# The first projection rewritten: values kept in SBUF, queries and keys stored as two parts, the norm ahead of the angles

**Profiler page.** How to read it: one execution, slowest core, us unless ns; L and a number is a source line. 1 busy time by engine, 2 the same in 40 slices (tenths; PEclk the granted TensorE clock), 3 DMA queues, 4 the chain that set the end, 5 groups by cost and what they waited for, 6 DMA issues and landing times. The chain is left out here.

```text
span 1150.4 us, 19173 instructions
## 1 busy us (share of the span) xinstructions
PE 953.4 (83%) x5518; PEld 705.7 (61%) x5518; DVE 692.2 (60%) x2030; ACT 533.4 (46%) x1340; POOL 486.8 (42%) x616
## 2 busy tenths in 40 slices
PE   4785789999799999679999999979972769999564
PEld 2443455565566666467777666668851669999441
DVE  7754457677396979567777777605347634333137
ACT  1225678778242424357787777612330035554220
POOL 5001256354678788712133223430001654445454
PEclk9798999999899999859999999989995589999675
DMA  5666874542668677888886777475618134447244
GB/s 178 225 244 188 240 235 138 164 129 76 215 221 299 220 258 278 303 218 226 217 202 191 201 202 196 123 178 163 193 47 273 34 110 136 135 132 137 89 119 123
DMA packets 167479, 208.64 MB, mean 181 GB/s; under 512 B 24498, under 2 KB 109265, under 8 KB 167378
## 3 DMA queue, kind: packets, MB, share of 16 engines
q1 hardware_dynamic: 155618, 183.77, 52.1%
q0 software_dynamic: 6048, 16.52, 6.1%
q10 hardware_dynamic: 5712, 7.13, 2.1%
HBM read 121.37 MB, written 85.85 MB: 180 GB/s over the span
## 5 line engine op out<-in xcount | busy, mean ns | idle before, releaser
L957 DVE CUSTOM_DVE_ANT_0 a_sm<-a_sc,keep_mask_qk 128x512 f32<-128x512 f32 (+3 forms) x256 | 118.4, 482 | 62.8 <-PE a_sc L873 60.1
L690 DVE CUSTOM_DVE_ANT_0 rope_x<-a_sc,keep_mask_qk 128x512 bf16<-128x512 f32 (+3 forms) x256 | 112.0, 487 | 68.7 <-PE a_sc L584 62.0
L945 ACT ACTIVATE a_probs<-a_sm,a_neg 128x512 f32<-128x512 f32 (+3 forms) x256 | 140.1, 551 | 10.3 <-DVE a_neg L957 10.3
L872 PE MATMUL a_sc<-a_ka,a_qa 128*128 128x512 f32 (+3 forms) x256 | 97.9, 383 | 23.2 <-POOL a_ka L854 15.3
L854 POOL CAST a_ka<-a_ka 64x512 fp32r<-64x512 f32 x64 | 38.9, 608 | 176.8 <-DMA a_qa<-qs 176.2
L1248 POOL TENSOR_TENSOR rope_rot<-rope_wqkv 128x512 f32<-128x512 f32 x64 | 94.3, 1491 | 32.0 <-DVE rope_wqkv L1313 32.0
L1804 POOL DMA_INDIRECT ex_y<-an,keep_ids x78 | 74.2, 951 | 74.9 <-PE ex_tb L1843 65.0
L878 PE MATMUL a_tp<-keep_ident,a_probs 128*128 128x128 f32 x640 | 105.1, 281 | 0.0
L1918 DVE COPY ex_w<-keep_w 128x514 f32 x78 | 33.7, 432 | 108.2 <-ACT ex_hid L1888 89.0
L1852 PE MATMUL ex_hb<-ex_xT,ex_w 128*128 128x128 f32 x624 | 87.1, 285 | 10.2 <-issue 5.2
L1863 PE MATMUL ex_yb<-keep_o_w,ex_hid 128*128 x312 | 83.8, 393 | 13.2 <-issue 7.1
(11 more groups left out here) (262 smaller groups left out, 2124.7 us busy)
## 6 DMA issues: line engine op xcount, KB each, us to landing
a_qa<-qs SPq DMA_DIRECT2D x128, 128.0 KB
ks<-rope_rot SPq DMA_DIRECT2D x56, 256.0 KB, 3.1
qs<-rope_rot SPq DMA_DIRECT2D x56, 256.0 KB, 2.6
ye<-ex_ysb SPq DMA_DIRECT2D x78, 128.0 KB
qs<-rope_qm SPq DMA_DIRECT2D x32, 256.0 KB, 2.6
vs<-rope_vout SPq DMA_DIRECT2D x16, 512.0 KB, 3.3
ks<-rope_qm SPq DMA_DIRECT2D x32, 256.0 KB, 3.5
a_ka<-ks SPq DMA_DIRECT2D x64, 128.0 KB
```

Source lines behind the costliest of these rows:

```text
L690: return dve.tensor_tensor_reduce(out=junk[:, JUNK[qb]:JUNK[qb] + n], in0=src, in1=c.mask_qk[:, S - n:S], scale=1.0, scalar=-3e38, op0=ALU ...
L872: pe.matmul(out[:, 0:n], qa[:, sl, P * qb:n], ka[:, sl, 0:n], start=True, stop=False)
L945: act.activation(probs[:, h % PR, rows(qb)], sm[:, h % SM, rows(qb)], ACT.Exp, bias=neg[:, h % 2, qb:qb + 1], scale=-1.0, accum_out=sums[: ...
L957: return dve.tensor_tensor_reduce(out=sm[:, h % SM, rows(qb)], in0=src[:, 0:n], in1=c.mask_qk[:, S - n:S], scale=-1.0, scalar=3e38, op0=AL ...
```

**Starting point.**

- median of three runs: 1159.53 us
- profiled execution: 1152.12 us
- its span, first to last instruction: 1150.4 us
- busy share of the span: PE, DVE, ACT, POOL: 83%, 60%, 46%, 42%
- first projection, up to the first load of the attention: 0 to 95.19 us
- first attention, up to the first load of the second projection: 95.19 to 293.97 us

**Reference program.**

```python
def _layernorm(x, axis=-1, eps=1e-05):
    m, v = jnp.mean(x, axis=axis, keepdims=True), jnp.var(x, axis=axis, keepdims=True)
    return (x - m) / jnp.sqrt(v + eps)

def _L0_xattn_ref(query, key, value, wq, bq, wk, bk, wv, bv, wo, bo):   # H, Dh = 16, 16
    q, k, v = query @ wq + bq, key @ wk + bk, value @ wv + bv           # each to (B, H, S, Dh)
    scores = jnp.einsum('bhqd,bhkd->bhqk', q, k) / jnp.sqrt(jnp.float32(Dh))
    scores = jnp.where(causal, scores, -jnp.inf)
    out = jnp.einsum('bhqk,bhkd->bhqd', jax.nn.softmax(scores, axis=-1), v)
    return out.transpose(0, 2, 1, 3).reshape(B, S, D) @ wo + bo

x = x + _L0_xattn_ref(_layernorm(x), ctx, ctx, ...)
x = x + _L0_ffn_ref(_layernorm(x), ...)     # its rotary tables: cos and sin of positions * theta
```

**Patch.** The block that made the identities is gone; its instructions now stand at the start of `project1`. Queries and keys are each stored as two parts, high and low, once: two stores for a unit instead of three. The scores multiply all four combinations, so the contraction has 4 x 16 = 64 rows instead of 48. A head is loaded by four DMAs: the queries with each row repeated (a broadcast in the source), the keys twice, into rows 0 to 31 and 32 to 63, and the row of zeros. The values are not stored and loaded: VectorE writes them into `c.v1`, 17 columns a head (16 values, one column of ones), where they stay, and TensorE reads 32 columns from each head's start. In `project1` VectorE takes the moments of batch 0 first and those of batch b + 1 ahead of the splits of batch b; ScalarE now makes the normalised x (into a tile of its own) and copies the turned x; x of batch b + 1 is turned at the end of batch b; the angles come in three pieces, one in each of the batches 0 to 2, the sine tables after batch 2; each weight has its own semaphore, and all loads of x and of the context are issued at once. GpSimd's fills are cut into smaller pieces.

```diff
-SP1 = 3 * D1
+SP1 = 4 * D1
+VROW = H * (D1 + 1)
...
@@ project1, gpsimd
-            pool.iota(count[:, :], pattern=[[1, S]], base=0, channel_multiplier=0).then_inc(counted, 1)
-            pool.memset(c.vout[:, :], 1.0).then_inc(ones_set, 1)
-            pool.wait_ge(ones_set, 1)
-            pool.memset(c.qm1[:, :, :].bitcast(F32), 0.0).then_inc(c.rows1, 1)
-            pool.memset(c.km1[:, :, :].bitcast(F32), 0.0).then_inc(c.rows1, 1)
...
+            pool.memset(c.ident[:, :], 0.0).then_inc(filled, 1)
+            pool.memset(c.mask_qk[:, :], 0.0).then_inc(filled, 1)
...
+            for b in range(B):
+                pool.memset(c.v1[:, SB * VROW * b:SB * VROW * (b + 1) + (P if b == B - 1 else 0)], 1.0).then_inc(ones_set, 1)
...
+            for rows in (c.qm1, c.km1):
+                for i in range(0, 8, 2):
+                    pool.memset(rows[P // 2:P, i:i + 2, :].bitcast(F32), 0.0).then_inc(rows_zero, 1)
...
@@ project1, sync
-                    sp.wait_ge(w_in, 16 * 6)
...
-                dst = (t["qs1"] if is_q else t["ks1"])[2 * b + m]
-                for n, src in enumerate((high, low, high) if is_q else (high, high, low)):
-                    sp.dma_start(dst[n], src[:, u % 4, :].bitcast(F32)).then_inc(stack_out[u % 4], 16)
-                if not is_q:
-                    n = 2 * b + m
-                    sp.wait_ge(v_full, 2 * (n + 1))
-                    for j in range(2):
...
+                stack = (t["qs1"] if is_q else t["ks1"])[8 * (2 * b + m):8 * (2 * b + m) + 8]
+                for part in range(2):
+                    dst = stack[:, part, :, :] if is_q else stack[:, :, part, :]
+                    sp.dma_start(dst, c.rot[:, u % 4, part, :]).then_inc(c.stack_out[u % 4], 16)
...
@@ project1, scalar
+            def turned_x(b):
+                for k in range(DC):
+                    n = DC * b + k
+                    act.wait_ge(x_turned, n + 1)
+                    act.activation(xT[:, k, S * b:S * b + S], tb[2 + n % 2][:, :], ACT.Copy).then_inc(x_copied, 1)
...
+            def normed(b):
+                act.wait_ge(norm_step, 3 * b + 3)
+                if b >= 2:
+                    act.wait_ge(x_turned, DC * (b - 1))
+                for i in range(SB):
+                    n = SB * b + i
+                    act.activation(xl[:, b % 2, i, :], x[:, n, :], ACT.Identity, bias=rstd[:, 3, n:n + 1],
+                                   scale=rstd[:, 2, n:n + 1]).then_inc(xl_ready, 1)
             turned_ctx(0)
             root(0)
+            normed(0)
...
             for b in range(B):
                 unit(4 * b)
                 unit(4 * b + 1)
                 if b + 1 < B:
+                    root(b + 1)
+                    if b == 0:
+                        turned_x(0)
+                    normed(b + 1)
                     turned_ctx(b + 1)
-                    root(b + 1)
                 unit(4 * b + 2)
                 unit(4 * b + 3)
-            for n, table in enumerate((c.sin, c.cos)):
-                act.wait_ge(reduced, n + 1)
-                act.activation(table[:, :], turn[:, n, :], ACT.Sin).then_inc(sine, 1)
+                if b + 1 < B:
+                    turned_x(b + 1)
+                if b == B - 2:
+                    for n, table in enumerate((c.sin, c.cos)):
...
@@ project1, tensor (order of one batch)
                 unit(4 * b, wk, cT)
                 unit(4 * b + 1, wk, cT)
                 values(2 * b)
+                if b == 0:
+                    turned_x(0)
                 values(2 * b + 1)
                 if b + 1 < B:
-                    turn(ctx_in, tb[0:2], b + 1, c_copied, c_turned)
-                pe.wait_ge(xl_ready, SB * (b + 1))
-                turn(xl, tb[2:4], b, x_copied, x_turned)
+                    turned_ctx(b + 1)
...
                 unit(4 * b + 2, wq, xT)
                 unit(4 * b + 3, wq, xT)
+                if b + 1 < B:
+                    turned_x(b + 1)
...
@@ project1, vector
+            moments(0)
+            inverse(0)
             for b in range(B):
+                if b + 1 < B:
+                    moments(b + 1)
                 parts(4 * b)
+                if b + 1 < B:
+                    inverse(b + 1)
                 parts(4 * b + 1)
-                for k in range(DC):
-                    n = DC * b + k
-                    dve.wait_ge(x_turned, n + 1)
-                    dve.tensor_copy(xT[:, k, S * b:S * b + S], tb[2 + n % 2][:, :]).then_inc(x_copied, 1)
-                if b + 1 < B:
-                    norm(b + 1)
+                values(2 * b)
+                values(2 * b + 1)
+                if b < 3:
+                    angles(b)
                 parts(4 * b + 2)
                 parts(4 * b + 3)
...
@@ attention1, sync
-                    cols = slice(D1 * r, D1 * r + D1)
-                    sp.dma_start(qm[0:SP1, r, :].bitcast(F32), interleaved(t["qs1"][h // 8][:, cols, :])).then_inc(loaded[r], 16)
-                    sp.dma_start(km[0:SP1, r, :].bitcast(F32), interleaved(t["ks1"][h // 8][:, cols, :])).then_inc(loaded[r], 16)
-                    sp.dma_start(qm[KR:KR + 1, r, :].bitcast(F32), zero[:, :]).then_inc(loaded[r], 16)
-            def load_values(n):
-                ge(sp, pv_done, 4 * (n - 2) + 4)
-                src = t["vs1"][n].rearrange("(kb p) d -> p kb d", p=P)
-                sp.dma_start(vals[:, n % 2, :, :, :].rearrange("p kb h d -> p kb (h d)"), src).then_inc(v_loaded[n % 2], 16)
+                    q = t["qs1"][h].rearrange("a d (o n) -> (a d) o n", o=1).to_broadcast([2 * D1, 2, S])
+                    k = t["ks1"][h].rearrange("d a n -> (d a) n")
+                    sp.dma_start(qm[0:SP1, r, :].bitcast(F32), q).then_inc(loaded[r], 16)
+                    for half in range(2):
+                        sp.dma_start(km[2 * D1 * half:2 * D1 * half + 2 * D1, r, :].bitcast(F32), k).then_inc(loaded[r], 16)
+                    sp.dma_start(qm[KR:KR + 1, r, :].bitcast(F32), zero).then_inc(loaded[r], 16)
...
@@ attention1, tensor
-                    mm = pe.matmul(ob[32 * hq:32 * hq + 32, P * kb:S], vals[:, n % 2, kb, hq, :],
+                    v = VROW * (SB * (n // SB) + kb) + (D1 + 1) * (4 * (n % SB) + hq)
+                    mm = pe.matmul(ob[32 * hq:32 * hq + 32, P * kb:S], c.v1[:, v:v + 32],
```

More of the change, by code:

```diff
@@ L74, in interleaved @@
     return x.rearrange("t d n -> d t n")
[L77 to L102, removed]
 def project1(nc, c, t):
@@ L124, in project1 @@
         c_in = [a.sem(f"c_in{b}") for b in range(B)]
[L125 to L134, removed]
+        wk_in, wv_in, wq_in, theta_in = (a.sem(n) for n in ("wk_in", "wv_in", "wq_in", "theta_in"))
+        filled, shaped, ones_set, rows_zero, counted = (a.sem(n) for n in ("filled", "shaped", "ones_set", "rows_zero", "counted"))
+        stat_done, norm_step, sq_done, xl_ready = (a.sem(n) for n in ("stat_done", "norm_step", "sq_done", "xl_ready"))
+        c_turned, x_turned, c_copied, x_copied = (a.sem(n) for n in ("c_turned", "x_turned", "c_copied", "x_copied"))
+        qk_mul, qk_full, high_done, split, v_mul, v_full = (a.sem(n) for n in (
+            "qk_mul", "qk_full", "high_done", "split", "v_mul", "v_full"))
+        bq_scaled, turned, reduced, sine = (a.sem(n) for n in ("bq_scaled", "turned", "reduced", "sine"))
         block = a.stack.enter_context(nc.Block())
@@ new lines, in angles @@
+            def angles(part):
+                n = 2 + 7 * (part - 1)
+                if part == 0:
+                    dve.wait_ge(counted, 1)
+                    dve.tensor_copy(angle[:, :], count[:, :]).then_inc(turned, 1)
+                    dve.wait_ge(theta_in, 64)
+                    dve.wait_ge(turned, 1)
+                    dve.tensor_scalar(angle[:, :], angle[:, :], theta[:, 0:1], None, ALU.mult).then_inc(turned, 1)
+                else:
+                    for s in angle_steps(part - 1, 0.25 * (part - 1)):
+                        dve.wait_ge(turned, n)
@@ L303, in angles, with moments @@
                         s().then_inc(turned, 1)
                         n += 1
-                        dve.wait_ge(turned, n)
+                    dve.wait_ge(turned, n)
+                    tr = turn[:, part - 1, :]
                     dve.tensor_scalar(tr, tr, -PI_BELOW, None, ALU.max).then_inc(reduced, 1)
-            def norm(b):
+            def moments(b):
                 dve.wait_ge(x_in[b], 16)
@@ L416, in attention1 @@
         loaded = [a.sem(f"loaded{i}") for i in range(8)]
-        v_loaded = [a.sem(f"v_loaded{i}") for i in range(2)]
         stored = [a.sem(f"stored{i}") for i in range(2)]
@@ L493, in inputs_stored @@
                 for i in range(4):
-                    sp.wait_ge(c.stack_out[i], 16 * 3 * batches)
-                for n in range(2 * batches):
-                    if n >= 2 * batches - 4:
-                        sp.wait_ge(c.v1_out[n % 4], 32 * (n // 4 + 1))
-            sp.wait_ge(c.rows1, 4)
+                    sp.wait_ge(c.stack_out[i], 32 * batches)
```

(1 more changed line is left out.)

180 lines of the change are left out of this document (92 added, 88 removed).

**Estimate beforehand.** TensorE was taken to lead both stages, with VectorE's angles delaying the start and SyncE's queue near its limit in the attention; projection -28 and first attention +19 give -9, so 1150 us, range 1136 to 1165.

**Effect.** Faster: a run takes 1.5% less time than it did.

The median after is 1140.5 us (1136.7 to 1141.9, four runs) against 1158.6 (1150.4 to 1162.8, four runs): a ratio of 0.985, interval 0.982 to 0.988, or -18.1 us (1.6%) where -9 was forecast. The profiled execution after took 1140.02 us, with a span of 1138.3.

The account below looks back on a forecast made before the run.

Parts of the forecast that it names:

- rival A: First attention: the extra loads cost nothing, so the projection's whole gain shows, 1131 us; chance 0.14.
- the prediction's own sign for A: First attention: quads staying at 10.5 us, rather than 11.4 us apart, would show that the extra loads cost nothing.
- Projection, -28 forecast: First projection: start, batches and end together gain 28 us after 2 given back for handoffs; bounds -13 to -35.
- The start: Start of the projection: norm ahead of angles, first key store near 15.4 us instead of 33.83, -18; bounds -12 and -21.
- The end: From the last batch's first k store to the attention's first load: about 9 us instead of 12.2, -3 (0 to -5).
- The batches: Projection: 13.4 us a batch instead of 16.4, three batches -9; bounds 0 and -11.
- Rivals B and C: Projection: B, VectorE's order keeps batches at 16.5 us or above, 1166; C, period only falls to 15.5, 1160; 0.14 each.
- First attention, +19 forecast: First attention: a fourth load a head lengthens SyncE's queue, net +19 us; bounds +9 to +24, about 12 less with cheaper loads.
- the queue takes over as the bound: First attention: with four loads a head SyncE's queue needs 11.4 us a quad, more than TensorE's 10.50.
- the price: First attention: each extra load issue costs 0.634 us like its neighbours, 40.6 us for 64; lower end 0.44 each.
- the cover: First attention: last head's load is issued 12 us before use and needs about 2; the other 10 us are eaten first.
- Weights of the values at odd offsets: First attention: a slower load of weights from the values, unpriced by any row, named as what would break the sum.

Follow-up runs that it names:

- both moves: Fill of ye moved behind the last head's loads, finished heads loaded by ScalarE; on the kernel after 1124.1 us, before 1153.0, after with GpSimd zero row 1117.0.

**Why the prediction was off.**

The direction held, a projection that gains and an attention that gives back, and 1140.5 lies in the range. But it lies 9.5 us below the point of 1150 and as far above rival A's 1131, and the prediction's own sign for A, quads that stay at 10.5 us, came true. A is not right for all that, since the attention did give back. The size failed in two terms, and the mechanism of the second with it.

*Projection, -28 forecast, -31.6 measured.* The start was sized right (16.67 us against 15.4; -17.2 for -18), with its main reason, VectorE's order, borne out by the run with angles first. The working puts the first k pair at the lower clock; the profile gives 1.00 for that stretch (13.71 to 19.89 us), so no row shows the lower level there, and the sum rests on the 6.18 us alone (5.80 after). The end gave -1.6 for -3. The batches were mis-sized: I took 13.4 us from TensorE's 12.6 at full clock and some handshakes, and they are 12.1, with TensorE busy throughout: 11.63 us in the batch shown, so the 12.6 was itself too high. They gave -12.8 for -9, and the 2 us put back for handoffs were not needed. Rivals B and C, in which VectorE's order sets the period, did not occur: VectorE is busy 9.90 of 11.63 us there.

*First attention, +19 forecast, +12.8 measured (two profiles each; +14.4 with before's first profile alone, +15.6 in the first pair).* The step that failed is "the queue takes over as the bound". Two errors in it partly cancel, which is luck. First the price: I gave each load 0.634 us, like its neighbours in before, and four to a head make 2.54. Measured is 2.31:

```profile
68.34 0.59 SPq L459 DMA_DIRECT2D rope_qm<-qs  x1
...
70.07 0.54 SPq L462 DMA_DIRECT2D rope_qm<-keep_mask_qk  x1
70.65 0.59 SPq L459 DMA_DIRECT2D rope_qm<-qs  x1
```

Two key loads take 1.05 together. A quad is then 4 x 2.31 + 1.24 = 10.5 us, exactly TensorE's pace and not above it, and quads stay 10.5 apart where nothing blocks. The queue from the first load to the last head's zero row takes 189.5 us (63.62 to 253.1), 16.3 more than before and not 28.8 more. Where the loads do cost 0.634 and a quad 11.8, as in before with a fourth load, the queue is longer than TensorE's quad and the stretch grows by 34: there the step holds. Second the cover: I let 10 us of the 12 between the last load and its use be eaten.

```profile
252.57 0.53 SPq L462 DMA_DIRECT2D rope_qm<-keep_mask_qk  x1
...
263.93 0.51 PE L590 MATMUL a_sc<-rope_km,rope_qm 128*128 128x512 f32 x2
```

11.4 us are still there at the end (12.1 before). TensorE does not fall in with the queue; it loses time at single places. A queue at TensorE's own pace never wins back a lead, so each hole is paid for almost in full: of the 12.84 us, 6.47 are the holes (14.7 against 8.2) and 6.37 what is left without them (8.0 and 6.4 of 14.4 with before's first profile alone). The row that should have told me was 155.82 in the earlier trace rows: I counted that stall as time of the queue, not as a wait that TensorE sees.

*Weights of the values at odd offsets*, named as a risk, cost nothing: 128x512 takes 605 ns in both kernels.

**What to carry to other kernels.**

Count the issues of a DMA queue as you count an engine's busy time, and price each kind from its own row. A queue brought up to the pace of its consumer looks harmless in steady state, but it no longer absorbs any long transfer or wait placed in it: move those to another queue or behind the last load, or take an issue out of every round. Before you drop rows of a contraction, compare the consumer's pace per round, not its waits.

**What the runs showed of the hardware.**

Where matmuls over 64 rows stood between matmuls over 128, TensorE lost time that no wait shows. In the kernel with 64-row scores, at granted clock 1.00, the pair of 64x384 scores is followed 0.43 us later by the next matmul, against 0.29 in the kernel with zero rows from GpSimd and both moves:

```profile
122.00 0.50 PE L589 MATMUL a_sc<-rope_km,rope_qm 64*128 64x384 f32 x2
122.43 0.39 PE L593 MATMUL a_st<-rope_qm,rope_km 128*128 128x256 f32 x1
```

```profile
119.37 0.45 PE L582 MATMUL a_sc<-rope_km,rope_qm 128*128 128x384 f32 x2
119.66 0.34 PE L586 MATMUL a_st<-rope_qm,rope_km 128*128 128x256 f32 x1
```

That the change of rows is the cause was not tried by itself.

A stall is paid twice. While TensorE waited behind the loads of finished heads its granted clock fell to 0.50, the lower of its two levels (1.2 of 2.4 GHz):

```profile
204.00:208.00 4.00, 0.00 (x0) 0.00 (x0) 0.00 (x0) 0.00 (x0) 0.00 (x0) 0.50 0.79 178
```

The first pair of scores behind that wait (209.64, above) takes 1.01 us, against 0.51 at 263.93.

With both moves and the zero row from GpSimd the attention runs at 0.96 to 1.00 from 100 to 220 us.
